# Attention and MLP block: q and k of batch 1 computed ahead of batch 0, and another layout of their DRAM scratch

**Profile.** How to read it: one execution, slowest core, us unless ns; L and a number is a source line. 1 busy time by engine, 2 the same in 40 slices (tenths; PEclk the granted TensorE clock), 3 DMA queues, 4 the chain that set the end, 5 groups by cost and what they waited for, 6 DMA issues and landing times.

```text
span 557.2 us, 19345 instructions
## 1 busy us (share of the span) xinstructions
PE 524.9 (94%) x6408; PEld 463.3 (83%) x6408; DVE 421.1 (76%) x1632; ACT 316.1 (57%) x666; POOL 340.6 (61%) x348
## 2 busy tenths in 40 slices
PE   3778899999999999999999999999999999999998
PEld 3767688787787887887878878779999999999997
DVE  4547788898989899899899898747665676666753
ACT  4316577677667777778777777683343222442240
POOL 4739798889889889889999888761112111121100
PEclk9959999999999999999999999999999999999999
DMA  8685876876876876877787485000000010000101
GB/s 289 179 161 104 167 116 146 176 131 124 171 143 111 173 152 104 162 171 114 170 174 120 109 168 80 3 2 20 19 19 19 19 38 19 19 19 19 38 21 39
DMA packets 38892, 56.05 MB, mean 101 GB/s; under 512 B 4742, under 2 KB 31692, under 8 KB 38860
## 3 DMA queue, kind: packets, MB, share of 16 engines
q1 hardware_dynamic: 37360, 53.53, 46.8%
q10 hardware_dynamic: 1500, 2.13, 1.7%
HBM read 34.63 MB, written 20.99 MB: 100 GB/s over the span
## 4 chain that ended last, share of the span: by engine, by line
PE 85%; DMA 5%; DVE 4%; issue 3%; ACT 2%; SPq 1%; DVEq 0%; POOL 0%; ACTq 0%
PE trans_ps L1054 11%; PE attn_ps L1070 10%; PE scores_ps L1038 10%; PE job_y L985 5%; PE attn_ps L985 5%; PE attn_ps L986 5%; PE attn_ps L987 5%; PE job_y L986 4%; PE job_y L987 4%; PE scores_ps L985 4%; PE scores_ps L987 4%; PE scores_ps L986 4%; PE job_y L994 3%; DMA stack<-qk_parts 2%; DVE shifted L805 2%
## 5 line engine op out<-in xcount | busy, mean ns | idle before, releaser
L356 POOL TENSOR_TENSOR shifted<-shifted,row_max 128x512 f32<-128x512 f32 x256 | 260.6, 1044 | 45.1 <-DVE row_max L805 44.7
L805 DVE CUSTOM_DVE_ANT_0 shifted<-scores_ps,bias 128x256 f32<-128x256 f32 x512 | 186.4, 420 | 42.3 <-PE scores_ps L1038 38.9
L1054 PE MATMUL trans_ps<-ident,shifted 64*128 64x64 f32 x2048 | 86.9, 224 | 4.3 <-issue 2.2
L1054 PEld LDWEIGHTS trans_ps<-ident,shifted 64*128 64x128 f32 x2048 | 78.6, 139 | 10.4 <-issue 10.1
L351 POOL TENSOR_TENSOR ln_rs<-ln_ve,minus_half 128x2 f32<-128x2 f32 x32 | 22.4, 701 | 102.9 <-DVE ln_ve L692 102.9
L510 ACT ACTIVATE more_probs<-trans_ps 128x512 f32<-128x512 f32 x128 | 69.6, 599 | 24.8 <-PE trans_ps L1054 24.7
L510 ACT ACTIVATE probs_t<-trans_ps 128x512 f32<-128x512 f32 x128 | 69.4, 597 | 25.1 <-PE trans_ps L1054 23.7
L1038 PE MATMUL scores_ps<-stack 49*128 49x256 f32 x512 | 65.4, 331 | 13.3 <-DMA stack<-qk_parts 9.8
L462 ACT ACTIVATE hT<-job_y,mod 128x256 f32<-128x256 f32 x32 | 16.3, 562 | 103.6 <-PE job_y L994 103.5
L1038 PEld LDWEIGHTS scores_ps<-stack 49*128 49x128 f32 x512 | 40.0, 187 | 35.9 <-issue 27.9
L985 PE MATMUL attn_ps<-w_hi,gelu_hi 128*128 128x256 f32 x240 | 68.3, 284 | 0.0
(11 more groups left out here) (179 smaller groups left out, 1271.8 us busy)
## 6 DMA issues: line engine op xcount, KB each, us to landing
stack<-qk_parts SPq DMA_DIRECT2D x186, 128.0 KB
qk_parts<-qk SPq DMA_DIRECT2D x30, 512.0 KB, 6.0
tokens<-in_x_dram SPq DMA_DIRECT2D x16, 256.0 KB, 5.0
out_dram<-result SPq DMA_DIRECT2D x15, 256.0 KB, 2.1
probs_t<-in_L_cond_Wmlp_dram SPq DMA_DIRECT2D x1, 1024.0 KB, 8.1
stack<-pad_scores SPq DMA_DIRECT2D x64, 4.0 KB
result<-in_L_cond_Wmlp_dram SPq DMA_DIRECT2D x4, 256.0 KB, 5.8
shifted<-in_L_cond_Wqkv_dram SPq DMA_DIRECT2D x1, 768.0 KB, 7.2
```

The source lines that it names most:

```text
L356: pool.tensor_tensor(s, s, row_max[:, u, :].unsqueeze(2).to_broadcast([P, 2, S]), ALU.subtract).then_inc(shift_done, 1)
L805: dve.tensor_tensor_reduce(out=shifted[:, u % 8, qt], in0=scores_ps[SCORE_BANKS[u]][:, qt], in1=bias[:, qt], scale=1.0, scalar=-FLT_MAX, o ...
L1054: last = pe.transpose(trans_ps[half][:, k, (2 * kt + qt) * 64:(2 * kt + qt + 1) * 64], shifted[rows, 2 * (p % 4) + k, qt, kt * P:(kt + 1) ...
```

**Starting point.**

| | before |
|---|---|
| median of 3 runs | 558.93 us (558.11 to 561.26) |
| profiled execution | 559.07 us |
| its span | 557.2 us |
| PE busy | 524.9 us (94%) |
| DVE busy | 421.1 us (76%) |
| POOL busy | 340.6 us (61%) |
| ACT busy | 316.1 us (57%) |

**Task.**

```python
h = adaln(x, t_vec, Wss1, bss1)
qkv = (h @ Wqkv + bqkv).reshape(B, L, 3, nh, hd)
scores = einsum('bhqd,bhkd->bhqk', q, k) / sqrt(hd) + attn_mask + attn_bias   # padded keys masked
out = einsum('bhqk,bhkd->bhqd', softmax(scores), v)
x = x + (out @ Wproj + bproj)
h2 = adaln(x, t_vec, Wss2, bss2)
return x + gelu(h2 @ Wmlp1 + bmlp1) @ Wmlp2 + bmlp2
```

**Modification.** q and k of batch 1 are both computed and split ahead of the steps of batch 0, as is the second modulation; their saves are issued earlier by SyncE; ScalarE issues its second group of stack loads later. In the scratch the half of the heads is the outer index, and the columns of the weights are ordered to match.

```diff
-    parts = nc.dram_tensor("qk_parts", (B, 4, 2, D, HALF, S), F32, kind="Internal").ap()
+    parts = nc.dram_tensor("qk_parts", (B, 4, 2, 2, D, HALF // 2, S), F32, kind="Internal").ap()
...
-            heads = slice(4 * half, 4 * half + 4)
...
-                src = parts[bass.ds(b, 1), sides, t, :, heads].rearrange("o x d m n -> d (o x) (m n)")
+                src = parts[bass.ds(b, 1), sides, t, half].rearrange("o x d m n -> d (o x) (m n)")
...
-            return w[:, c, 0:2 * H].rearrange("p (t d h m) -> p t h m d", h=2, m=4, d=D)[:, :, half]
+            return w[:, c, 0:2 * H].rearrange("p (t h d m) -> p t h m d", h=2, m=4, d=D)[:, :, half]
...
@@ SyncE
             load_first(sp, 0)
             load_x(3)
+            save_both(1)
             load_w2(0)
             load_x(4)
-            next_stack(1)
+            next_stack(1, saved=True)
...
@@ ScalarE
-            load_first(act, 1)
+            act.wait_ge(first_saved[0], 32)
+            load_rows(act, 0, 0, 1)
+            act.wait_ge(qkv_bias_ready, 1)
+            round_q(1)
+            round_k(1, job_x)
+            load_rows(act, 0, 1, 1)
             act.wait_ge(consts_ready, 1)
             install_v(0, 0)
-            act.wait_ge(qkv_bias_ready, 1)
-            round_q(1)
...
@@ VectorE
             split_q(1)
+            split_k(1, job_x)
             shift_of(2)
+            add_mod_bias(1)
...
-                    if s == 1 and not prev:
-                        add_mod_bias(1)
...
@@ TensorE
             q_tiles(1)
+            pe.wait_ge(v_evacuated, 1)
+            k_tiles(1, job_x)
+            pe.wait_ge(qkv_bias_sum, 1)
+            modulation(1, ld_wss2)
...
-                    if s == 0 and not prev:
-                        pe.wait_ge(qkv_bias_sum, 1)
-                        modulation(1, ld_wss2)
...
-                    if s == 2 and not prev:
-                        pe.wait_ge(v_evacuated, 1)
-                        k_tiles(1, job_x)
```

More of the change, by code:

```diff
@@ L215, in save_first @@
             eng.wait_ge(split, t + 1)
-            eng.dma_start(parts[0, x0:x0 + 2, t].rearrange("x d h n -> (d h) x n"),
+            eng.dma_start(parts[0, x0:x0 + 2, t].rearrange("x a d m n -> (a d m) x n"),
                           qk[:, x0:x0 + 2, t].bitcast(F32)).then_inc(first_saved[t], 16)
@@ L277, in save_side @@
             def save_side(b, x0):
-                sp.dma_start(parts[bass.ds(b, 1), x0:x0 + 2].rearrange("o x j d h n -> (o d h) (x j) n"),
+                sp.dma_start(parts[bass.ds(b, 1), x0:x0 + 2].rearrange("o x j a d m n -> (o a d m) (x j) n"),
                              qk[:, x0:x0 + 2].rearrange("p x j n -> p (x j) n").bitcast(F32)).then_inc(parts_saved, 16)
@@ L285, in load_half, with save_both @@
                     load_rows(sp, b, t, half)
-            def next_stack(b):
+            def save_both(b):
                 sp.wait_ge(q_split, 2 * b + 2)
@@ L293, in next_stack @@
                 save_side(b, K_HI)
+            def next_stack(b, saved=False):
+                if not saved:
+                    save_both(b)
                 for t in range(2):
@@ L590, in batch @@
             def batch(b, odd, prev=True, prev2=True, nxt=True, nxt2=True, nxt3=True, chunk=None, chunk_next=None,
-                      w2_part=None, k_ps=job_y):
+                      w2_part=None):
                 for s in range(PAIRS):
-                    if s == (0 if k_ps is job_y else 3) and nxt:
-                        round_k(b + 1, k_ps)
+                    if s == 0 and nxt and prev:
+                        round_k(b + 1, job_y)
                     if s == 1 and prev:
@@ L623, in batch @@
                         round_weights(w2_raw, w2_hi[:, 2 * w2_part:2 * w2_part + 2])
-            batch(0, 0, prev=False, prev2=False, k_ps=job_x)
+            batch(0, 0, prev=False, prev2=False)
             act.wait_ge(qkv_bias_ready, 2)
@@ L737, in _ @@
             dve.wait_ge(ld_rows, 16 * 5)
-            dve.tensor_copy(qk_rows_apart.rearrange("t (d h m) -> t m h d", d=D, h=2),
+            dve.tensor_copy(qk_rows_apart.rearrange("t (h d m) -> t m h d", d=D, h=2),
                             qk_rows.rearrange("t (m h d) -> t m h d", d=D, h=2)).then_inc(qk_rows_ready, 1)
@@ L879, in split_h2, with batch @@
                 split_modulated(c)
-            def batch(b, prev=True, prev2=True, nxt=True, nxt2=True, nxt3=True, chunk=None, chunk_next=None, k_ps=job_y):
+            def batch(b, prev=True, prev2=True, nxt=True, nxt2=True, nxt3=True, chunk=None, chunk_next=None):
                 for s in range(PAIRS):
@@ L888, in batch @@
                     bias_and_max(b, 2 * s + 1)
-                    if s == (0 if k_ps is job_y else 3) and nxt:
-                        split_k(b + 1, k_ps)
+                    if s == 0 and nxt and prev:
+                        split_k(b + 1, job_y)
                     if s == 0 and nxt3:
@@ L921, in batch @@
                         normalize(b - 1, 1)
-            batch(0, prev=False, prev2=False, k_ps=job_x)
+            batch(0, prev=False, prev2=False)
             batch(1, prev2=False)
```

**Forecast.** After the prologue TensorE was taken to bound the kernel. Gains of 3.6 + 2.4 + 3.2, about 9 us, were cut by VectorE to about 6, giving 553 us, range 548.5 to 557.5.

**Outcome.** Run time stayed within half a per cent, down by 0.46%.

| | before | changed |
|---|---|---|
| median, first measurement (20 runs each) | 558.99 us (556.64 to 561.26) | 557.16 us (552.67 to 560.17) |
| ratio | | 0.9954 (0.9939 to 0.9970) |
| median, second measurement (21 and 8 runs) | 560.01 us | 555.99 us |
| ratio | | 0.9928 (0.9894 to 0.9963) |
| profiled execution, its span | 559.07, 557.2 us | 552.91, 551.1 us |

The gain is 1.8 us in one measurement and 4.0 us in the other. The profiled execution of the changed kernel is one of its fastest; it is 6.2 us faster than that of before. So the one trace shows where time can be saved, and the list of all executions must say how much of it usually is saved.

The account below looks back on a forecast made before the run.

Parts of the forecast that it names:

- where it acts: Between first scores of batch 0 (31.78 us) and of batch 1 (57.38); the gain there carries to the end as a shift.
- the moved work fits: Before batch 0's first scores: second modulation (3.59 us) and batch 1's k tiles (about 2.4) fit TensorE's 6.55 us wait.
- batch 1's wait goes: Ahead of batch 1: k saved some 15 us earlier, so the last 3.24 us wait for its stack goes.
- VectorE takes part of the gain: Batch 1's first scores reuse a bank VectorE must have read; its score wait is 5.5 us, about 1 us work moves ahead.
- 6 of 9 us: Up to batch 1's first scores: TensorE alone would gain about 9 us, of which about 6 come through VectorE.
- the price of the moved work: In TensorE's wait for the first stack: 3.6 us gained for the second modulation, 2.4 for batch 1's k tiles.
- the clock may then stay at its upper level: In the stretch before batch 1, where the granted clock was 0.50: it may stay up; no size given.
- the delay feared from the early saves: 1 MB of early saves competes with loads, delays batch 0 by 6 us or more; about 562 us; slower had chance 0.06.
- The layout as nothing: In the scratch: both layouts hold a row's four heads together in 4 KB, DMA does not bound later batches; no effect.

Follow-up runs that it names:

- fillers: Changed kernel plus 54 small matmuls of 16 columns, results unread, placed where TensorE waited before and within batch 0: 570.87 us, ratio 1.0226 (1.0182 to 1.0270).

**Why the prediction was right in its place and too large in its size.**

**The main cause of the outcome.** The change lets batch 1 start earlier, because the k tiles of batch 1 and the second modulation run in TensorE's wait for the first stack, and because the stack of batch 1 no longer waits for k. The order makes at least most of it: with the order alone changed, the kernel took 0.9934 (0.9901 to 0.9968) of the time before, with order and layout 0.9928 (0.9894 to 0.9963). In the two profiled executions the first scores of batch 1 moved from 57.38 to 51.13 us, and the span from 557.2 to 551.1. Usually the gain is smaller, since the stretch at half clock stays and now lies on batch 0's own steps: in another, more ordinary execution of the changed kernel those scores stood at 55.86 us. The medians fell by 1.8 us (ratio 0.9954, 0.9939 to 0.9970) and in a second measurement by 4.0 us. The forecast was 553 us, 6 us or 1.1% less than before; 557.16 lies inside its range, but 1.8 us is a third of the forecast gain, and the 0.46% of the ratio less than half of the 1.1%.

**Right: where it acts.** The prediction said that only the stretch up to the first scores of batch 1 counts and that it carries to the end as a shift. The rest of the span was 499.8 us before and 500.0 and 499.9 in two traces after.

**Right: the moved work fits, and batch 1's wait goes.** k tiles and modulation ended at 28.5 us, 2.46 us before the stack landed. The wait of 3.24 us for the stack of batch 1 went in both traces.

**Right in effect, not in the working: VectorE takes part of the gain.** The prediction let 6 of 9 us through, because VectorE would use up its 5.5 us of waiting for scores. It did not: from the first scores of batch 0 to those of batch 1 it still waited 4.9 us for them in the faster trace and 7.5 in the other. What it took came step by step: TensorE waited for row maxima 3.24 and 3.8 us, as much as the stack's wait had cost. That the two sizes agree is luck in part.

**Wrong: the price of the moved work, and with it 6 us as the likely gain.** The prediction took 3.6 + 2.4 us for modulation and k tiles, as they stood in the trace before, the first wholly and the second for three quarters of its time at half clock. In their new place, at the upper clock, they took 1.85 and 1.41 us, 3.3 together. With this term alone put right, the forecast gain of 6 us is 3.3, beside the measured 1.8 and 4.0. The difference, 2.7 us, was the clock's cost and not the work's, and it is saved only if TensorE does less in the clock's low stretch. It did not: work that followed came under it instead.

A sum with the right price goes so for the more ordinary trace after, with 16.7 us at half clock. The moved work gives 3.3 us. The waits from batch 0's first scores on are about 4.1 us as before (before: 3.24 for the stack, 0.6 for row maxima, 0.2 besides), so 0. The stack landed 0.3 us later. And the half clock lies on more work: at 0.50, TensorE was busy 10.3 us after batch 0's first scores in the trace before and 14.2 in this one, of which half the difference, 1.9 us, is lost. 3.3 - 0.3 - 1.9 is 1.1, and 1.5 us were measured (57.38 to 55.86). In the faster trace the same sum is 3.3, and 0.8 of waits, 0.8 of an earlier stack and 1.0 of less work at half clock, 5.9 of 6.25 us. So the prediction's 6 us met this trace by luck: it had 9.9 us at half clock, which only 2 of 28 executions had, and the prediction's sum has neither the earlier stack nor the clock.

**Wrong: "the clock may then stay at its upper level".** It was no term of the sum, but it hid the risk. All 28 executions of the changed kernel had 9.9 us or more at half clock, 15 of them about 20 us or more. Compared at equal mean clock, the change gives 4.2 us where the mean clock is 0.987 to 0.988, 3.2 at 0.984 to 0.985, and 4.1 at 0.981 to 0.982. Each further us at half clock goes with 0.37 us of time, so the 2.4 us more that the changed kernel had on average (18.6 beside 16.2) take about 0.9 us by this estimate.

**Not seen: the delay feared from the early saves.** The stack landed at 30.94 us in one trace after and 32.11 in another, before at 31.78. The later of the two goes with a clock that was released 2 us later ahead of it, and not with the saves, which are the same in both.

**The layout as nothing.** Packets (38892) and the time from the issue of batch 1's stack to its use (8.5 and 8.6 us) agree. Yet the layout alone took 0.9963 (0.9941 to 0.9985) of the time before. About half of that goes with less time at half clock in its executions, and the rest is open; so a small gain from the layout by itself is neither shown nor ruled out.

**What stays open.** What makes the clock fall and come back, and whether the change itself lengthens the time at half clock. The first 20 executions of the changed kernel say that it does (19.3 us on average, before 16.2), the second 8 do not (16.8), nor do the 8 with the order alone (15.9). Extra work of TensorE in the wait of the kernel before did not raise it (16.0 beside 15.4), and about 3 us less work ahead of batch 0 in the changed kernel left it at 16.9.

**What to carry to other kernels.**

Work moved out of a stretch at half clock is to be priced at the upper clock: what it costs beyond that belongs to the stretch, and falls on whatever takes its place. Where an effect is a few us and one profile's clock differs from the next, list time and mean clock of every execution, and compare at equal clock before naming a gain. When a start-up stretch feeds a steady one, the distance from the first steady step to the end is a good check: it was constant within 0.3 us over five traces, of the two kernels and of each half of the change, and 2 us longer in a trace where the clock fell again after that step.

**What the runs showed of the hardware that was not expected.**

Every trace opens at the lower clock. At 15 us, products of 256 columns start every 0.21 us, as they do in the stretches granted 0.50, and from 17.4 to 20.8 us on, by trace, every 0.12 us. The profile has no clock record for this opening and prints 1.00, so neither its stretches nor the mean clock of an execution count it.

After that TensorE's clock fell to 0.50 once or twice in each profiled execution of these kernels, and three times with fillers in the waits, always between 24 and 66 us. In the kernel before it stayed at 0.50 from 32 to 42 us although TensorE was busy for all of these 10 us; with the fillers it was at 0.50 for 17 us of unbroken work. The Trainium skill, "TensorE: Matmul & The Clock Gate", part "The HAM clock gate (the "warmup" mystery)", says that the throttled state is the default and that activity releases it. The opening agrees: the release comes after TensorE has worked without a pause from 14.2 to 14.7 us on. In the trace before, the first fall too comes after idle time (from 25.2 us on, 0.50 by 29 us). In the kernel with fillers the fall at 24 us has TensorE busy without a pause for 9.7 us ahead of it, and busy time at 0.50 did not release it for 17 us; so here the measurement differs from a reading of that rule by busy time alone.

Among executions of one and the same kernel the time at half clock went from 9.9 to 31.3 us (28 executions of the changed kernel), and at 0.37 us each that goes with most of the spread of its times, 552.2 to 560.2 us.
